# Turning P by DMA transposes instead of on TensorE, in a fused cross-attention, self-attention and feed-forward kernel

## The chip, the cores and the metric
One Trainium2 chip; the kernel runs on all 8 cores, each with 16 of the 128 batch rows, with no traffic between the cores. The metric is the device time in microseconds of the slowest core, smaller is better.

## What is computed
A perceiver block on x (128 x 32 x 256) and a context (128 x 257 x 256). Cut to the part that the change touches:
```
q = rmsnorm(layernorm(x) @ Wq + bq) * qn_w        # 16 heads of 128
k = rmsnorm(ctx @ Wk + bk) * kn_w                 # 4 heads of 128, each shared by 4 heads of q
v = ctx @ Wv + bv
p = softmax(q k^T / sqrt(128) + mask)             # 32 queries, 257 keys
x = x + (p v) @ Wo
x = x + self_attention(layernorm(x))              # not touched
x = x + feed_forward_with_experts(layernorm(x))   # not touched
```
The kernel computes its matrix products from f16 pairs: a value is split into a high half (rounded) and a low half (what is left), and a product is the sum of three terms.

## The kernel before
`cross_attention` goes over tiles t of four batch rows (128 rows of x) and in each over i = 0 to 3, so that row j = 4t + i. I call one pass over i a step. Every engine runs its own in-order queue, with semaphores between them; the order of work in a step is written out by hand in each engine's `tile` function, and it is a software pipeline: in the step of row j, K and V of row j are projected, the scores and the softmax of row j - 1 are made, and P V of row j - 2 is summed. On top of it, step 0 turns the tile's Q and the normed x (L836 to L844), step 1 projects the next tile's Q (L820), step 2 projects with Wo (L815) and squares and sums the next Q (L490, L682), step 3 norms it on GpSimd (L392).

In one step, before the change:
- TensorE: turns P of row j - 2 (`P0`, `P1`, eight 128x128 f32 transposes, L766) and its ends (`Pe`, L771), projects K1, turns K, projects V0, the four score matmul groups (L792), V1, the sums (L802 to L813), the extra work of this step, and K0 of the next row.
- ScalarE: the high halves of P (L445), the squares of K (`square_k`), the high halves of K, V0, the context (L473), the four exponentials (L480), one piece of the weight stream for later stages in rows 0 to 9 (`stream.high`, L485), V1, the squares of Q, the high half of the output (L500), in step 0 the four high halves of Q (L506).
- VectorE: bias of K0, the low halves of P (L598), bias of K1, low halves of K, scale, mask and minimum of the scores (L633), K's norm (L639), reciprocal and scale for P (L645, L647), the low halves of V (L650, L656), `stream.low` (L659), in step 2 the residual from Wo (L673), the Q sums and q_ms, in step 0 the low halves of Q, in step 1 the bias of the four Q parts (L712), the low half of the output (L718).
- GpSimd: copies the last key into kT (`k_end`, L359), which the scores wait for, then k_ms and k_r (L369, L371), the low half of the context (L375), the scaling of P (L380) and its last column in three pieces (L384 to L387). In step 2 it multiplies Q by the norm weights (`weigh_q`, L322), in step 3 it makes q_r (L394) and norms Q (`norm_q`, L328).
- SP issues the loads: the context row, a piece of the stream, v_end. It waits for little, and runs about two steps ahead.

PSUM banks are given out by `BankCount` in the order of `order_t` (three banks for turns) and `order_m` (two for projections); a `None` keeps a slot free.

Of the kernel before, what the change touches and what calls it, by code (L numbers as in the profile page):

```python
# [30 lines left out]
SE = 257  # L31
KT = 2
# [101 lines left out]
def cross_attention(nc, io, sb_x, w, stream, tiles):  # L134
# [5 lines left out]
    with ExitStack() as ctx:  # L140
# [15 lines left out]
        kT = [sb(f"kT{n}", [P, 2, XKV, SE], F16) for n in range(2)]  # L156
# [4 lines left out]
        p_fs = [sb(f"p_f{n}", [P, XKV, SE]) for n in range(2)]  # L161
        p_f = p_fs[0]
# [18 lines left out]
        q_sq = sb("q_sq", [P, XH * XD])  # L181
# [12 lines left out]
        kn, bv = s_n[:, 0, 0:XD], flat(p_f)[:, XKV * XD:2 * XKV * XD]  # L194
# [10 lines left out]
        c_hi, v_hi, k_sqd, exp_done, o_hi, q_sqd, kT_hi, pT_hi, qT_hi, nT_hi = (  # L205
            sem(n) for n in ("c_hi", "v_hi", "k_sqd", "exp_done", "o_hi", "q_sqd", "kT_hi", "pT_hi", "qT_hi", "nT_hi"))

        c_lo, k_rs, k_end, p_nd, p_end_hi, p_ends, n_rs, q_rs, q_wd = (
            sem(n) for n in ("c_lo", "k_rs", "k_end", "p_nd", "p_end_hi", "p_ends", "n_rs", "q_rs", "q_wd"))

        k_msd, k_nd, p_scd, n_msd, n_xd, q_msd, q_nd = (
            sem(n) for n in ("k_msd", "k_nd", "p_scd", "n_msd", "n_xd", "q_msd", "q_nd"))
# [8 lines left out]
        def order_t(t, i):  # L221
            j = row(t, i)
            out = []
            out += ["P0", "P1", "Pe"] if has(j - 2) else [None] * 3
            out += ["K0", "K1"] if has(j - 1) else [None] * 2
            out += ["E"] if j == 0 else []
            if i == 0:
                out += ["Q0", "Q1", "Q2", "Q3"] if has_tile(t) else [None] * 4
            if i == 0:
                out += ["X"] if has_norm(t + 1) else [None]  # L230
            return out + ([None] if i == 3 else [])

        def order_m(t, i):
# [5 lines left out]
            out += ["W", None] if i == 2 and has_tile(t - 1) else []  # L239
# [22 lines left out]
        def _(sp):  # L262
# [5 lines left out]
            sp.dma_start(w["wqk"][:], spread(io["qn"])).then_inc(kvb_in, 16)  # L268
            sp.dma_start(kn, spread(io["kn"])).then_inc(kvb_in, 16)
# [24 lines left out]

# [18 lines left out]
        def _(pool):  # L313
            by_head = lambda ap, half: ap[:, half * XH // 2 * XD:(half + 1) * XH // 2 * XD].rearrange("p (h d) -> p h d", h=XH // 2)

            def weigh_q(t, half):

                pool.wait_ge(m_read, projs.emptied(t, 1, f"Q{2 * half + 1}"))
                pool.wait_ge(weighed, 1)
                if has_tile(t):  # L320
                    pool.wait_ge(t_fill, turns.filled(t, 0, "Q3"))
                pool.tensor_tensor(by_head(q_w, half), by_head(q_b, half), w["wqk"][:].unsqueeze(1).broadcast_to([P, XH // 2, XD]),  # L322
                                   ALU.mult).then_inc(q_wd, 1)

# [14 lines left out]
            def tile(t):  # L339
                for i in range(BT):  # L340
# [36 lines left out]
                    if has(j - 1):  # L377
                        p_f, ends = p_fs[(j - 1) % 2], p_end[:, 0:XKV * XR].rearrange("p (k r) -> p k r", k=XKV)
# [21 lines left out]
        def _(act):  # L400
            def square_q(t, half):
# [3 lines left out]
                wait(act, q_msd, t + 1)  # L405
                act.activation(q_sq[:, at], q_b[:, at], ACT.Square).then_inc(q_sqd, 1)
# [13 lines left out]
            def high_turned(t, i, name, out, src):  # L420

                act.wait_ge(t_fill, turns.filled(t, i, name))
                return act.activation(out, src(bank_t[turns.bank(t, i, name)][:]), ACT.Copy)  # L423

            def tile(t):
                for i in range(BT):
# [37 lines left out]

                    if has(j):
# [1399 lines left out]
```

## Time and profile before
| | us |
|---|---|
| median of 3 runs | 578.82 (577.39 to 586.37) |
| the profiled execution | 579.63 |
| its span, slowest core (core 2) | 577.2 |
| spans of the 8 cores | 571.5 to 577.2 |
| mean granted TensorE clock, core 2 | 0.878 |

All times of rows are microseconds from the start of core 2's span, in the profiled execution; a mean is given in ns. The bracket at the end of a timeline row is the idle time of the engine just ahead of it and what ended it.

### The profile page before, as it was taken

Reading aid. Unit: us, or ns where it says so; the run is one execution under the profiler, and the core shown is the slowest. Engines: PE = TensorE matmul, PEld = TensorE weight load, DVE = VectorE, ACT = ScalarE, POOL = GpSimd, SP = SyncE. Lnnn points to the kernel's source line nnn. Section 1 sums busy time; section 2 is a strip of 40 time slices with the busy share of each in tenths; the row PEclk is TensorE's granted clock in tenths of the full one; section 3 lists DMA queues with packets and bytes.
Section 4 is the critical chain, followed back from the end, with each engine's and each line's share of the span. In section 5 each row is a group of like instructions: output and inputs, shape, how many; then the busy total and the mean of one; then the engine's idle time right before and its main releaser. Section 6 shows DMA issues by size and latency. Waiting matters only on the chain. (4 is left out here: it accounts for less than half of the span.)

```text
span 577.2 us, 8642 instructions; the slowest of 8 cores (571.5 to 577.2 us)
## 1 busy us (share of the span) xinstructions
PE 430.1 (75%) x3070; PEld 255.3 (44%) x3070; DVE 390.8 (68%) x729; ACT 292.4 (51%) x754; POOL 267.7 (46%) x251
## 2 busy tenths in 40 slices
PE   1275797799987999878998773667748766579995
PEld 0021444455654556545565542345535444335532
DVE  6456678777876785866846439698998994266222
ACT  3233746755765646657645114455665554235440
POOL 4147237844459245482412146464676443115431
PEclk9686899989998999989997597697988877669997
DMA  8733011112202003000000033111222110000001
GB/s 204 200 70 110 12 47 57 57 56 57 57 2 56 20 1 113 19 2 3 8 1 1 0 124 101 31 45 56 72 79 74 33 32 22 11 1 0 1 0 36
DMA packets 24218, 27.00 MB, mean 47 GB/s; under 512 B 2672, under 2 KB 19792, under 8 KB 23904
## 3 DMA queue, kind: packets, MB, share of 16 engines
q1 hardware_dynamic: 24176, 26.46, 16.1%
q8 instruction: 24, 0.39, 0.3%
q14 instruction: 18, 0.15, 0.1%
HBM read 24.65 MB, written 1.80 MB: 46 GB/s over the span
## 5 line engine op out<-in xcount | busy, mean ns | idle before, releaser
L748 PE MATMUL proj<-wkv_hl,c_hl 128*128 128x512 f16 x384 | 100.6, 402 | 8.9 <-DVE v_hl L532 4.8
L748 PEld LDWEIGHTS proj<-wkv_hl,c_hl 128*128 128x128 f16 x384 | 36.9, 102 | 48.8 <-issue 16.7
L369 POOL TENSOR_SCALAR k_ms<-k_ss 128x8 f32<-128x8 f32 x16 | 3.1, 196 | 98.9 <-ACT k_sq L412 98.6
L795 PE MATMUL score<-kT,qT 128*128 128x257 f16 x192 | 31.8, 309 | 20.7 <-issue 10.1
L380 POOL TENSOR_TENSOR p_f<-p_f,p_scl 128x1028 f32<-128x1028 f32 x16 | 30.4, 1899 | 33.0 <-DVE p_scl L647 33.0
L1272 PE MATMUL a_proj<-a_wqkv,nT 128*128 128x512 f16 x144 | 37.4, 405 | 10.3 <-DVE nT L1225 5.3
L412 ACT ACTIVATE k_sq<-k_b 128x128 f16<-128x128 f32 x128 | 37.7, 303 | 14.0 <-DVE k_b L543 14.0
L633 DVE CUSTOM_DVE_ANT_0 s_n<-score,mask_all 128x257 f32<-128x257 f32 x64 | 25.6, 424 | 26.9 <-PE score L795 26.4
L480 ACT ACTIVATE p_f<-s_n,s_min 128x257 f32<-128x257 f32 x64 | 31.9, 500 | 14.1 <-DVE s_min L633 13.8
L748 PE MATMUL proj<-wq_hl,nT 128*128 128x512 f16 x96 | 25.6, 424 | 16.6 <-DVE a_rot_q L712 11.5
L1492 POOL TENSOR_TENSOR m_h<-m_hf,m_h 128x512 f16<-128x512 f32 (+1 forms) x18 | 21.2, 1193 | 34.3 <-ACT m_h L1521 34.2
L423 ACT ACTIVATE late<-turn 128x512 f16<-128x512 f32 x32 | 17.8, 595 | 37.0 <-PE turn L740 36.6
L810 PE MATMUL sum<-late,v_hl 128*128 128x128 f16 x384 | 34.3, 229 | 1.3 <-DVE pT_end L601 1.3
L795 PEld LDWEIGHTS score<-kT,qT 128*128 128x128 f16 x192 | 16.8, 106 | 38.4 <-DVE kT L538 12.5
L1019 POOL TENSOR_TENSOR a_s<-a_s,a_pscl 128x512 f32<-128x512 f32 x8 | 9.1, 1140 | 51.8 <-DVE a_pscl L1216 51.8
L639 DVE TENSOR_TENSOR k_n<-k_b,k_r 128x1024 f32<-128x1024 f32 x16 | 27.4, 1712 | 5.5 <-POOL k_r L371 5.5
L1293 PE MATMUL a_proj<-a_wo,a_oT 128*128 128x256 f16 x192 | 30.0, 329 | 0.7 <-DVE a_oT L1179 0.7
L1620 DVE TENSOR_TENSOR m_hf<-m_up,m_sg 128x512 f32<-128x512 f32 (+1 forms) x18 | 12.1, 688 | 26.0 <-PE m_up L1700 10.9
L1001 POOL TENSOR_TENSOR a_qks<-a_qk,a_rot_q 128x512 f32<-128x512 f32 x16 | 27.3, 1723 | 3.4 <-DVE a_qk L1122 3.4
L810 PEld LDWEIGHTS sum<-late,v_hl 128*128 128x128 f16 x384 | 24.4, 102 | 8.9 <-DVE pT_end L601 1.5
L500 ACT ACTIVATE late<-sum 128x512 f16<-128x512 f32 x16 | 9.5, 596 | 36.8 <-PE sum L812 20.1
L371 POOL TENSOR_TENSOR k_r<-k_ms,minus_half 128x8 f32<-128x8 f32 x16 | 26.2, 1639 | 1.3
(232 smaller groups left out, 1131.5 us busy)
## 6 DMA issues: line engine op xcount, KB each, us to landing
c_in<-in_ctx SPq DMA_DIRECT2D x16, 256.0 KB, 2.8
w_stage<-in_a_Wqkv SPq DMA_DIRECT2D x6, 512.0 KB, 4.6
w_stage<-in_Wq SPq DMA_DIRECT2D x4, 512.0 KB, 9.5
w_stage<-in_Wo SPq DMA_DIRECT2D x4, 512.0 KB, 4.0
w_stage<-in_a_Wo SPq DMA_DIRECT2D x4, 512.0 KB, 5.8
a_v<-v_rows SPq DMA_DIRECT2D x32, 64.0 KB, 2.0
biases<-in_bq SPq DMA_DIRECT2D x1, 1024.0 KB, 12.1
biases<-in_a_b SPq DMA_DIRECT2D x1, 1024.0 KB, 5.8
```

The source lines that it names most:

```text
L371: pool.tensor_tensor(k_r[:], k_ms[:], w["minus_half"][:, 0:KT * XKV], ALU.pow).then_inc(k_rs, 1)
L380: pool.tensor_tensor(p_f[:], p_f[:], p_scl[:].unsqueeze(2).broadcast_to([P, XKV, SE]), ALU.mult).then_inc(p_nd, 1)
L412: act.activation(k_sq[:, c, k * XD:(k + 1) * XD], k_b[:, c, k * XD:(k + 1) * XD], ACT.Square, accum_out=k_ss[:, c * XKV + k:c * XKV + k + ...
L480: ins = act.activation(p_fs[(j - 1) % 2][:, k, :], s_n[:, k, :], ACT.Exp, bias=s_min[:, k:k + 1], scale=-1.0, accum_out=p_sum[:, k:k + 1])
L633: dve.tensor_tensor_reduce(out=s_n[:, k, :], in0=bank_s[k % 2][:], in1=w["mask"][:], scale=-(XD ** -0.5), scalar=3e38, op0=ALU.add, op1=AL ...
L639: dve.tensor_tensor(k_n[:].rearrange("p c (k d) -> p (c k) d", k=XKV), k_b[:].rearrange("p c (k d) -> p (c k) d", k=XKV), k_r[:].unsqueeze ...
L748: ins = pe.matmul(out[0:a.shape[-1], 0:b.shape[-1]], a, b, start=(n == 0), stop=(n == len(terms) - 1))
L795: ins = pe.matmul(bank_s[k % 2][:], qT[:, x, k, b].rearrange("p g s -> p (g s)"), kT[(i - 1) % 2][:, y, k, :], start=(n == 0), stop=(n == 2))
L810: pe.matmul(bank_o[:, k, :], v_hl[b][:, x, c, k * XD:(k + 1) * XD], pT[:, y, k, c, :], start=(c == 0 and n == 0), stop=False)
L1001: pool.tensor_tensor(qk_s[u % 2][:, 0:UH, a, :], qk[u % 2][:, 0:UH, 1 - a, :], w["rot_q"][:, 1, heads, a * ROT:(a + 1) * ROT], ALU.mult).t ...
L1272: ins = pe.matmul(out[:, 0:b.shape[-1]], a, b, start=(n == 0), stop=(n == len(terms) - 1))
L1293: ins = pe.matmul(bank_m[projs.bank(t, 0, "W")][:, 0:HID], oT[u % 2][:, a, n, g].rearrange("p b s -> p (b s)"), w["Wo"][:, b, (half(u) * U ...
```

## The change
P is split into its halves in SBUF right after its scaling: the high half by ScalarE, which waits for the scaling in its queue, the low half by GpSimd. SP then issues two DMA transposes, one per half, into one of two buffers `pT`. TensorE's P turns, ScalarE's high and VectorE's low halves from PSUM go. `Pe` stays on TensorE. There is one `p_f` where there were two. The norm weights of Q and K are held by partition, and applied when Q's turns leave PSUM, as a per-partition scale; `weigh_q` goes. The Q turns write their columns in the order b, g, s, so that they are read in one piece. V1 is projected between the second and the third score group; its high half, and the low half of V0, move with it. `stream.high` now stands behind the high half of P on ScalarE, and V0's low half ahead of K's norm, the scale of P behind V1's low half on VectorE. Both biases of K stand together; the sum of Q's first half stands ahead of `stream.low`. SP loads context row j + 3 where it loaded row j + 2.

The core of the diff:
```diff
@@ sync @@
+                    if has(j + 3):
+                        wait(sp, c_lo, j + 2)
+                        sp.dma_start(c_in[(i + 1) % 2][:], io["ctx"][j + 3].rearrange("(d p) e -> p d e", p=P)).then_inc(ctx_loaded[(i + 1) % 2], 16)
...
+                    if has(j - 1):
+                        wait(sp, o_fill, j - 2)
+                        for l, split in enumerate((p_hi, p_lo)):
+                            sp.wait_ge(split, j)
+                            sp.dma_start_transpose(out=pT[(j - 1) % 2][:, l].rearrange("p k c n -> p (k c) n"),
+                                                   in_=p_hl[:, l].rearrange("p k e -> p (k e)")).then_inc(pT_in, 16)
@@ gpsimd @@
                         pool.tensor_tensor(ends[:, :, 1], p_f[:, :, LAST], ends[:, :, 0], ALU.subtract).then_inc(p_ends, 1)
-                    if i == 2 and has_tile(t + 1):
-                        weigh_q(t, 0)
-                        weigh_q(t, 1)
+                        pool.wait_ge(p_hi, j)
+                        pool.tensor_tensor(p_hl[:, 1], p_f[:, :, 0:LAST], p_hl[:, 0], ALU.subtract).then_inc(p_lo, 1)
@@ scalar @@
-                    if has(j - 2):
-                        wait(act, o_fill, j - 2)
-                        act.wait_ge(v_saved, 16)
-                        for half in range(2):
-                            high_turned(t, i, f"P{half}", pT[:, 0, 2 * half:2 * half + 2].rearrange("p k c n -> p (k c n)"),
-                                        lambda bank: bank).then_inc(pT_hi, 1)
...
+                    for k in range(XKV):
+                        if has(j - 1):
+                            if k == 0:
+                                wait(act, p_ends, j - 1)
+                                wait(act, p_lo, j - 1)
+                            act.wait_ge(s_read, XKV * (j - 1) + k + 1)
+                            act.activation(p_f[:, k, :], s_n[:, k, :], ACT.Exp, bias=s_min[:, k:k + 1], scale=-1.0,
+                                           accum_out=p_sum[:, k:k + 1]).then_inc(exp_done, 1)
+                        if k == 1 and has(j):
+                            high_v(t, i, 1)
+
+                    if i == 2 and has_tile(t + 1):
+                        square_q(t, 0)
+
                     if has(j - 1):
+                        act.wait_ge(p_nd, j)
+                        wait(act, pT_in, 32 * (j - 1))
+                        act.activation(p_hl[:, 0], p_f[:, :, 0:LAST], ACT.Copy).then_inc(p_hi, 1)
 
                     if has(j) and j < STREAM_ROWS:
                         stream.high(act, 6 + j)
@@ vector @@
                         bias_k(t, i, 0)
+                        bias_k(t, i, 1)
 
                     if has(j - 2):
                         wait(dve, o_fill, j - 2)
-                        for half in range(2):
...
-                            low_turned(t, i, f"P{half}", pT_hi, 2 * (j - 2) + half + 1, pT[:, 1, at].rearrange("p k c n -> p (k c n)"),
-                                       pT[:, 0, at].rearrange("p k c n -> p (k c n)"), lambda bank: bank)
...
+                        if k == 1 and has(j):
+                            low_v(t, i, j, 0)
...
+                    if has(j):
+                        low_v(t, i, j, 1)
+
                     if has(j - 1):
-                        dve.wait_ge(exp_done, j)
+                        dve.wait_ge(exp_done, XKV * j)
...
+                    if i == 2 and has_tile(t + 1):
+                        sum_q(t, 0)
 
                     if has(j) and j < STREAM_ROWS:
                         stream.low(dve, 6 + j)
@@ tensor @@
                     if has(j - 2):
-                        pe.wait_ge(p_nd, j - 1)
-                        for half in range(2):
-                            turn(t, i, f"P{half}", [p_fs[j % 2][:, k, c * P:(c + 1) * P] for k in (2 * half, 2 * half + 1) for c in range(KT)])
                         pe.wait_ge(p_ends, j - 1)
                         turn(t, i, "Pe", [p_end[:]], w["ident"])
...
+                        if k == 1 and has(j):
+                            project_kv(t, i, "V", 1)
 
                     if has(j - 2):
                         pe.wait_ge(t_read, turns.emptied(t, i, "Pe"))
+                        pe.wait_ge(pT_in, 32 * (j - 1))
```

## Rows read from the trace of the kernel before
**Rows 1.** By stretch: length, PE, PEld, DVE, ACT, POOL busy, clock, DMA share, GB/s.
```profile
164.00:177.00 13.00, 11.66 (x82) 6.68 (x81) 11.74 (x24) 10.15 (x35) 6.24 (x8) 1.00 0.25 57
...
177.00:198.00 21.00, 16.35 (x96) 9.38 (x97) 13.13 (x31) 11.96 (x38) 13.80 (x14) 0.84 0.06 18
...
198.00:216.00 18.00, 17.24 (x109) 9.32 (x109) 15.12 (x29) 9.76 (x34) 6.40 (x8) 1.00 0.00 0
...
216.00:234.00 18.00, 16.67 (x132) 11.46 (x130) 11.09 (x23) 10.64 (x35) 10.14 (x10) 1.00 0.27 91
...
267.00:279.50 12.50, 11.81 (x84) 6.82 (x83) 10.51 (x23) 8.80 (x32) 5.53 (x8) 1.00 0.03 8
```

**Rows 2.** Who waited for whom, 108.6 to 308.5 us: us in total, times, longest.
```profile
PE score L795 <- issue: 10.1, 3, 3.5
```

**Rows 3.** Groups by line, 0 to 330 us: busy us, mean ns, idle before.
```profile
L375 POOL TENSOR_TENSOR c_hl<-c_in,c_hl 128x512 f16<-128x512 f32 x16 | 19.0, 1189 | 2.1 <-ACT c_hl L473 2.1
...
L740 PE MATMUL turn<-ident,p_f 128*128 128x128 f32 (+1 forms) x136 | 18.4, 275 | 6.4 <-DVE p_f L563 4.1 <-POOL p_f L380 1.3 <-DVE qT L538 1.0
...
L538 DVE TENSOR_TENSOR late<-turn,late 128x512 f16<-128x512 f32 x32 | 20.6, 684 | 4.2 <-ACT late L423 4.2
...
L322 POOL TENSOR_TENSOR a_rot_q<-a_rot_q,wqk 128x1024 f32<-128x1024 f32 x8 | 18.7, 2350 | 3.2 <-DVE a_rot_q L712 3.2
...
L394 POOL TENSOR_TENSOR q_r<-q_ms,minus_half 128x16 f32<-128x16 f32 x4 | 11.6, 2898 | 0.0
```

**Rows 4.** Timeline, step 3 to step 0 of the third tile: start us, us.
```profile
168.81 0.84 PE L795 MATMUL score<-kT,qT 128*128 128x257 f16 x6 [0.32 <-DVE kT L538]
...
179.94 3.75 POOL L328 TENSOR_TENSOR a_rot_q<-a_rot_q,q_r 128x1024 f32<-128x1024 f32 x2
...
184.15 0.22 POOL L359 COPY kT<-biases 128x8 f16<-128x8 f16 x1
...
184.48 2.92 PE L795 MATMUL score<-kT,qT 128*128 128x257 f16 x12 [3.53 <-issue]
```

**Rows 5.** Timeline, step 1 of the third tile to its step 2.
```profile
202.92 0.84 PE L795 MATMUL score<-kT,qT 128*128 128x257 f16 x6 [0.32 <-DVE kT L538]
...
205.30 2.01 DVE L639 TENSOR_TENSOR k_n<-k_b,k_r 128x1024 f32<-128x1024 f32 x1
...
206.09 1.04 ACT L125 ACTIVATE a_wqkv<-w_stage 128x1024 f16<-128x1024 f32 x1
...
208.72 1.95 DVE L131 SCALAR_TENSOR_TENSOR a_wqkv<-w_stage,a_wqkv 128x1024 f16<-128x1024 f32 x1
...
210.59 1.33 DVE L712 SCALAR_TENSOR_TENSOR a_rot_q<-proj,biases 128x512 f32<-128x512 f32 x2
...
220.40 0.84 PE L795 MATMUL score<-kT,qT 128*128 128x257 f16 x6 [0.42 <-DVE kT L538]
```

**Rows 6.** Timeline, step 0 of the third tile.
```profile
187.19 2.77 PE L748 MATMUL proj<-wkv_hl,c_hl 128*128 128x512 f16 x6
...
187.78 1.22 DVE L639 TENSOR_TENSOR k_n<-k_b,k_r 128x1024 f32<-128x1024 f32 x1
...
194.41 1.57 ACT L423 ACTIVATE qT<-turn 128x512 f16<-128x512 f32 x3 [1.30 <-PE turn L740]
```

**Rows 7.** Timeline, step 2 of the third tile to its step 3.
```profile
231.93 1.45 PE L748 MATMUL proj<-wkv_hl,c_hl 128*128 128x512 f16 x6 [0.61 <-DVE x_all L673]
...
238.96 0.84 PE L795 MATMUL score<-kT,qT 128*128 128x257 f16 x6 [0.32 <-DVE kT L538]
```

**Rows 8.** DMA issues: count, KB each, median us to landing.
```profile
c_in<-in_ctx SPq DMA_DIRECT2D x16, 256.0 KB, 2.8
...
p_f<-in_ctx_last SPq DMA_DIRECT2D x1, 16.0 KB, 14.6
```

**Rows 9.** Timeline, the end of cross attention.
```profile
317.69 1.90 POOL L380 TENSOR_TENSOR p_f<-p_f,p_scl 128x1028 f32<-128x1028 f32 x1 [9.45 <-DVE p_scl L647]
...
322.82 0.82 PE L810 MATMUL sum<-late,v_hl 128*128 128x128 f16 x6 [1.33 <-DVE pT_end L601]
```

More of the change, by code:

```diff
@@ L31 @@
 SE = 257
+KW = 272
 KT = 2
@@ L155, in cross_attention @@
         k_n = sb("k_n", [P, KT, XKV * XD])
-        kT = [sb(f"kT{n}", [P, 2, XKV, SE], F16) for n in range(2)]
+        kT = [sb(f"kT{n}", [P, 2, XKV, KW], F16) for n in range(2)]
         v_hl = [sb(f"v_hl{n}", [P, 2, KT, XKV * XD], F16) for n in range(BT)]
@@ L160, in cross_attention @@
         s_min = sb("s_min", [P, XKV])
-        p_fs = [sb(f"p_f{n}", [P, XKV, SE]) for n in range(2)]
-        p_f = p_fs[0]
+        p_f = sb("p_f", [P, XKV, SE])
+        p_hl = sb("p_hl", [P, 2, XKV, LAST], F16)
         p_sum = sb("p_sum", [P, XKV])
@@ L203, in cross_attention @@
             sem(n) for n in ("t_fill", "t_read", "m_fill", "m_read", "s_fill", "s_read", "o_fill", "o_read"))
[L205 to L212, printed above, removed]
+        c_hi, v_hi, k_sqd, exp_done, o_hi, q_sqd, kT_hi, p_hi, qT_hi, nT_hi = (
+            sem(n) for n in ("c_hi", "v_hi", "k_sqd", "exp_done", "o_hi", "q_sqd", "kT_hi", "p_hi", "qT_hi", "nT_hi"))
+        c_lo, k_rs, k_end, p_nd, p_lo, p_end_hi, p_ends, n_rs, q_rs, q_nd = (
+            sem(n) for n in ("c_lo", "k_rs", "k_end", "p_nd", "p_lo", "p_end_hi", "p_ends", "n_rs", "q_rs", "q_nd"))
+        k_msd, k_nd, p_scd, n_msd, n_xd, q_ssd, q_msd = (
+            sem(n) for n in ("k_msd", "k_nd", "p_scd", "n_msd", "n_xd", "q_ssd", "q_msd"))
+        pT_in = sem("pT_in")
         row = lambda t, i: BT * t + i
@@ L221, in order_t @@
         def order_t(t, i):
[L222 to L231, printed above, removed]
+            out = ["Pe"] if has(row(t, i) - 2) else []
+            out += ["E"] if row(t, i) == 0 else []
+            out += ["K0", "K1"] if has(row(t, i) - 1) else []
+            out += ["Q0", "Q1", "Q2", "Q3"] if i == 0 and has_tile(t) else []
+            return out + (["X"] if i == 0 and has_norm(t + 1) else [])
         def order_m(t, i):
@@ L238, in order_m @@
             out += ["V1"] if has(row(t, i)) else []
-            out += ["W", None] if i == 2 and has_tile(t - 1) else []
+            out += ["W"] if i == 2 and has_tile(t - 1) else []
             out += ["Q0", "Q1", "Q2", "Q3"] if i == 1 and has_tile(t + 1) else []
@@ L377, in tile @@
                     if has(j - 1):
-                        p_f, ends = p_fs[(j - 1) % 2], p_end[:, 0:XKV * XR].rearrange("p (k r) -> p k r", k=XKV)
+                        ends = p_end[:, 0:XKV * XR].rearrange("p (k r) -> p k r", k=XKV)
                         pool.wait_ge(p_scd, j)
@@ L418, in high_v, with high_turned @@
                 act.activation(v_hl[i][:, 0, c, :], bank_m[projs.bank(t, i, f"V{c}")][:], ACT.Copy, scale=1 / WS).then_inc(v_hi, 1)
-            def high_turned(t, i, name, out, src):
+            def high_turned(t, i, name, out, src, scale=1.0):
                 act.wait_ge(t_fill, turns.filled(t, i, name))
-                return act.activation(out, src(bank_t[turns.bank(t, i, name)][:]), ACT.Copy)
+                return act.activation(out, src(bank_t[turns.bank(t, i, name)][:]), ACT.Copy, scale=scale)
             def tile(t):
@@ L707, in tile @@
                             dve.wait_ge(bias_in, 16)
-                        wait(dve, q_wd, 2 * (t + 1))
+                        wait(dve, q_nd, 2 * (t + 1))
                         wait(dve, q_sqd, 2 * (t + 1))
@@ L838, in tile @@
                         for k in range(XKV):
-                            turn(t, i, f"Q{k}", [q_w[:, h * XD:(h + 1) * XD] for h in range(k * XG, (k + 1) * XG)])
+                            wait(pe, t_read, turns.held_before(t, i, f"Q{k}")[1])
+                            out = bank_t[turns.bank(t, i, f"Q{k}")][:].rearrange("p (b g s) -> p b g s", b=BT, g=XG)
+                            for g in range(XG):
+                                h = k * XG + g
+                                ins = pe.transpose(out[:, :, g, :], q_w[:, h * XD:(h + 1) * XD], w["ident32"][:])
+                            ins.then_inc(t_fill, 1)
                     if i == 0 and has_norm(t + 1):
```

109 lines of the change are left out of this document (43 added, 66 removed).

## The prediction
> **What bounds the kernel now.** I read the busy time by stretches first [rows 1]. The reader is to see that cross attention, which ends near 328 us (the first oT after the last sums at 322.82 [rows 9]), is a chain of sixteen steps, one per batch row, and that TensorE is busy for 90 to 96% of most of them at a full granted clock; self-attention and the feed-forward, behind it, are not touched and only move as a block. A pattern of four steps repeats: call it step 0, 1, 2 or 3 after `i`. One is different: step 0 takes 21 us with TensorE busy for 16.4, at a mean granted clock of 0.84. The list of waits says where [rows 2]: three times TensorE stands ahead of the scores, 10.1 us in all, with the releaser given only as "issue". The timeline of the crossing from step 3 to step 0 tells what it is [rows 4]: GpSimd norms Q (two operations, 3.75 us), then computes n_r, then copies the last key (`k_end`, L359) at 184.15, and the scores start at 184.48. So at three of the sixteen crossings GpSimd's queue sets the time; elsewhere it is TensorE with ScalarE and VectorE close behind. The groups by line [rows 3] give the prices, the timelines of steps 1, 0 and 2 [rows 5 to 7] give the order in which ScalarE and VectorE serve TensorE.
>
> **The removals.** TensorE's P turns: 128 transposes, 18.4 us busy in the group (the p_end turns are not in it), some 1.1 us a row [rows 3]. On ScalarE 32 high copies of P go (0.6 us each), on VectorE 32 subtractions of 684 ns (20.6 us), on GpSimd 8 weighings of 2.35 us (18.7 us). The weighings lie in step 2, where GpSimd otherwise waits, so I take nothing for them. The bank rotation changes as well, and K0 after Wo no longer waits for x_all (0.61 us a tile) [rows 7]. If all additions were hidden, the gain would be 16 x 1.1 + 3 x 0.6 = some 19 us.
>
> **The additions.** A row now needs, after the exponentials: reciprocal and p_scl, GpSimd's scaling (1.90 us [rows 9]), p_hi on ScalarE, p_lo on GpSimd, two transposes from SP's queue. p_hi is a 128x1024 copy to f16, as the stream's high copy: 1.04 us [rows 5]. p_lo is the c_lo operation twice as wide: 2 x 1.19 = 2.3 us or a little more [rows 3]; below that, the scaling of nearly the same size takes 1.9, above it, beside VectorE, up to 3.2 (k_n takes 1.22 alone and 2.01 beside GpSimd's c_lo, and I let GpSimd slow by as much) [rows 3, 5, 6]. I take 2.3.
> The transposes have no row. The nearest is c_in, also 256 KB on the same queue: 2.8 us; the slowest small DMA landed after 14.6 us, at the crowded start [rows 8]. I take 3 us, nearest to c_in, and keep up to 15. At 3 us P lands near 14 us after the scores began, while the sums that read it begin at 17 or more: hidden, save at the end of the stage. The Trainium skill, Advanced Engine Details and Errata, X-Bar Transpose (TRN2), says that such a DMA is about as fast as a plain one; by that the sum would be the one below.
>
> **One step, laid out anew.** Scores 0 and 1 start at 0; V1 now stands between them and scores 2 and 3, which end at 2.85 (0.7 + 1.3 + 0.85). s_n ends 3.3, k_n 4.55 (1.22, c_lo is over by then), low_v 5.25, p_scl 5.6, scaling 7.55 on GpSimd, p_hi 8.65. ScalarE stands from about 4.1 to 7.55, as its queue is in order, and behind p_hi wait: the stream's high copy (to 9.7), square_q(1), oT's high (0.6), in step 0 the four Q highs, and then the next step's square_k and kT. Before, the stream's high copy started 3.2 us after the scores (206.09 against 202.92) and its low copy on VectorE 5.8 after (208.72) [rows 5]; now they start at 8.65 and 9.75. GpSimd: the ends to 8.25, p_lo 8.7 to 11.0. The effect by crossing, from scores to scores:
> - Step 1 to 2, before 17.5 us [rows 5]. VectorE's Q biases stand behind the stream's low copy. Before the first began 7.7 after the scores (210.59), now at 9.75 + 1.95 = 11.7. Q0 and Q1 fill both banks by 7.9, so TensorE waits for 12.4, then Q2, Q3, K0 of 1.3 each to 16.35; VectorE: oT low and bias_k0 to 17.15; ScalarE: square_k 1.2, kT highs 1.1; last kT low, 20.2. Scores at 20.3, +2.8, for the three tiles that project Q here: +8.4. In the last tile (no Q, no stream) the chain is oT high 9.25, oT low, bias_k0 10.6, square, kT: 13.6 against 12.5 [rows 1]: +1.1.
> - Step 2 to 3, before 18.6 [rows 7]. Before, after x_all came both Q sums (2.33), q_ms, oT low, bias_k0, two P lows, kT; now one sum of 1.2 and no P low. Without a stream piece: x_all ends at 11.1, sum 12.3, bias_k0 13.9, scores at 16.9, -1.7. With one, x_all waits until 11.7: 17.9, -0.7. In the first tile there is no Wo to hide the stream: some +1.6. In the last no Q sum: -2.1. Together -2.9.
> - Step 3 to 0, before 15.7 [rows 4]. `k_end` now comes after p_lo: 11.0 + q_r 2.9 [rows 3] + norm 3.75 + 0.7 for n_r and the copy (183.69 to 184.37) and gaps, near 18.7, in the two tiles with a stream piece beside p_lo 19.4 or so. +3.8 each, three times: +11.4. The removed turn only makes TensorE wait from earlier.
> - Step 0 to 1, before 18.4. The Q highs began 9.9 after the scores (194.41) [rows 6]. The scores come from a long stand at a low clock, and V1, now ahead of scores 2 and 3, took 2.8 us there (187.19) instead of the 1.45 of a K0 at full clock [rows 6, 7]; so their end slips from 2.85 to 4.9 at worst. p_hi then ends at 10.7, stream 11.8, oT 12.4, the Q highs 12.9 on; VectorE's Q0 low only at 14.9 behind the stream's low; Q3's turn, X, Pe, K1, kT: scores at 21.7, or 19.7 with a full clock. I take +3 for each of three: +9.
> - The first row: GpSimd and VectorE orders let K0 start before k_n and the Q lows come a little earlier: -2.
> - The end of the stage: after the last scaling (317.69 + 1.9) P's turn, copies and sum led to 322.82 [rows 9]; now p_hi, p_lo (to 323.0) and a landing of 3 us: 326 to 327. +4. Nothing covers it.
> The sum: 8.4 + 1.1 - 2.9 + 11.4 + 9 - 2 + 4 = 29.0 us. The loads of the norm weights, the Q turns with a strided output, the copies with a per-partition scale and the fourth-ahead load of c_in I cost at nothing: same sizes, and early loads are hidden by a whole step. SP's queue now waits in each step for p_lo, and the next c_in and weight piece go out behind the transposes; they are needed a step later (12 us or more against 2.8 for c_in), which covers them; if not, the wait falls on ScalarE and costs what is missing.
> The profiled execution took 579.6 us with a span of 577.2; the sum is made against it, and it stands 0.8 above the median of 578.8. 579.6 + 29.0 = 608.6, against the median 608.
>
> **The rivals.**
> A. TensorE stays the bound and all new work is hidden. For it: its busy share of up to 96% in three of four steps [rows 1], ScalarE at 54 to 78%, and VectorE loses 20 us. Against: ScalarE's queue order, which shares do not show. It gives 579 - 19 = 560 us. This is the rival on the other side: the mechanism is the removed P turn in steps 1 and 2, -1.1 us and more each, and it decides if ScalarE reaches p_hi without delaying the stream's high copy by more than some 2 us, so that the Q biases are as early as now.
> B. The delays and the gains balance. The stall of ScalarE is then mostly cover that steps 1 and 2 have to spare, and only GpSimd's path (+11.4) and the end (+4) stay, against some 13 from P turns: 579 + 2, between 570 and 590.
> C. The transposes bound the kernel. p_hi of a row waits for the landing of the last row's pair, so a step is at least the pair plus 1.05 us. Steps come to 18.2 us on average in my layout, so this decides from 17 us a pair. For it: no row shows a transpose, and the upper end of 15 us a DMA would allow it; against: 2.8 us for the same bytes. At 21 us a pair the fifteen crossings grow by 4 each and the end by 17: some 680 us. At 7 us a DMA only the last tile and the end lose: 615.
> The Trainium skill, VectorE: DVE Perf Modes, The three transpose paths, gives a 128x128 block 1309 ns through the DMA crossbar; eight blocks one after the other would be, as an estimate from that page, 10.5 us a DMA and 21 a pair, rival C.
> D. That the change doesn't do what it says: nothing in the diff suggests a P turn left on TensorE; under 1 in 100, counted with B.
>
> **How the numbers follow.** My layout 0.58, A 0.12, B 0.18, C 0.12. The layout's own error is a dozen us: each crossing can be off by 1 (k_n beside c_lo +0.8, V1 at full clock -2). Its own range is 592 to 628. Faster holds A (0.12); B lies within 2% mostly, with the layout's low tail 0.17; slower is the rest, 0.71. Two per cent is about what a measurement of this kernel can tell from no change. The range reaches into B below and a mild C above: 578 to 640, leaving out A and the heavy C.
>
> **What would show it.** Right: no P turn on TensorE; p_hi on ScalarE with an idle time of over 2 us ahead of it, released by GpSimd's scaling; the Q biases released by the stream's low copy and TensorE waiting between Q1 and Q2; the stand ahead of the scores of step 0 grown from 3.5 to about 7 us, right behind `k_end`; the last sum waiting for a DMA. Wrong: ScalarE's wait short or the scores less than 17 us apart in steps 1 (A or B); TensorE's sums waiting for pT_in in each step, or p_hi waiting for it (C). The forecast falls if cross attention ends before 335 us, or after 390.

## The result, and the profile after

| | before | after |
|---|---|---|
| median, us | 582.53 (577.39 to 586.37, 4 runs) | 624.54 (622.13 to 625.47, 4 runs) |
| profiled execution, its span | 579.63, 577.2 | 625.47, 623.7 |
| spans of the 8 cores | 571.5 to 577.2 | 608.3 to 623.7 |

The change makes the kernel slower: the ratio is 1.0797, with a 95% interval of 1.0741 to 1.0853. The forecast was 608, with a range of 578 to 640; the profiled spans differ by 46.5 us where the sum said 29.0. Some executions of any of these kernels are some per cent longer, with a lower clock on part of the chip, so here and below a ratio compares only the others, and none is given where too few are left.

I first split the 46.5 us (core 2 before, core 4 after). In each core's timeline I took the start of the scores of every row, and the first projection of self-attention. A crossing is the time from the start of one row's scores to the start of the next row's. In tiles 1, 2, 3 and the last:

| crossing | before | after | sum of the differences | forecast |
|---|---|---|---|---|
| step 1 to 2 | 17.4 17.5 17.5 12.1 | 22.8 22.2 22.2 13.6 | +16.2 | +9.5 |
| step 2 to 3 | 15.9 18.6 18.6 18.0 | 17.5 17.9 16.7 15.9 | -3.1 | -2.9 |
| step 3 to 0 | 15.3 15.7 14.8 | 21.1 19.1 18.1 | +12.4 | +11.4 |
| step 0 to 1 | 17.0 18.4 17.7 | 22.0 22.3 19.5 | +10.6 | +9 |
| last step 3 to the row of no new K | 11.6 | 11.1 | -0.5 | 0 |
| first scores | 67.0 | 63.2 | -3.8 | -2 |
| last scores to self-attention | 23.9 | 26.3 | +2.4 | +4 |
| self-attention to the end | 240.1 | 252.4 | +12.3 | 0 |

Most terms stand within 2 us of the forecast. One is too small by 6.7 us (step 1 to 2), and one was not in it (+12.3).

The timeline of step 1 of the second tile, after, in the form of [rows 5]:
```profile
146.52 0.83 PE L787 MATMUL score<-kT,qT 128*128 128x257 f16 x6
...
151.53 2.76 PE L740 MATMUL proj<-wq_hl,nT 128*128 128x512 f16 x12
...
152.08 1.90 POOL L378 TENSOR_TENSOR p_f<-p_f,p_scl 128x1028 f32<-128x1028 f32 x1 [2.05 <-DVE p_scl L644]
154.01 1.06 ACT L480 ACTIVATE p_hl<-p_f 128x1024 f16<-128x1024 f32 x1 [3.32 <-POOL p_f L378]
...
154.97 1.04 ACT L126 ACTIVATE a_wqkv<-w_stage 128x1024 f16<-128x1024 f32 x1
155.14 3.32 SPq L297 DMA_TRANSPOSE late<-p_hl  x2
155.15 2.06 POOL L387 TENSOR_TENSOR p_hl<-p_f,p_hl 128x1024 f16<-128x1024 f32 x1 [0.49 <-ACT p_hl L480]
...
156.05 2.24 DVE L132 SCALAR_TENSOR_TENSOR a_wqkv<-w_stage,a_wqkv 128x1024 f16<-128x1024 f32 x1 [4.05 <-ACT a_wqkv L126]
...
157.15 1.22 POOL L357 COPY kT<-biases 128x8 f16<-128x8 f16 x1
158.21 1.28 DVE L704 SCALAR_TENSOR_TENSOR a_rot_q<-proj,biases 128x512 f32<-128x512 f32 x2
...
158.94 4.36 PE L740 MATMUL proj<-wq_hl,nT 128*128 128x512 f16 x12 [4.65 <-DVE a_rot_q L704]
...
163.14 1.46 PE L740 MATMUL proj<-wkv_hl,c_hl 128*128 128x512 f16 x6
...
165.52 0.31 ACT L409 ACTIVATE k_sq<-k_b 128x128 f16<-128x128 f32 x1 [9.02 <-DVE k_b L538]
...
168.73 0.83 PE L787 MATMUL score<-kT,qT 128*128 128x257 f16 x6 [0.41 <-DVE kT L533]
```
Read it downwards as one chain. ScalarE stands for 3.32 us, as p_hi waits for GpSimd's scaling. The stream's high copy stands behind p_hi in the same queue, its low copy on VectorE waits 4.05 us for that, Q's biases stand behind the low copy, and they begin 11.7 us after the scores (158.21 - 146.52), the forecast's number. TensorE has filled both banks with Q0 and Q1 and stands for 4.65 us, until 12.4 after the scores, as forecast. What the forecast lacks is the next row's duration: Q2 and Q3, 12 matmuls, take 4.36 us, where Q0 and Q1 took 2.76 in the same step. TensorE leaves its stand at the low clock, and runs these 1.6 us longer: for both pieces of TensorE's work the same core gives (length, PE, PEld, DVE, ACT, POOL busy, clock, DMA share, GB/s)
```profile
151.50:154.30 2.80, 2.79 (x13) 1.09 (x12) 0.47 (x3) 0.29 (x1) 2.16 (x3) 1.00 0.00 0
158.90:163.30 4.40, 4.36 (x13) 1.68 (x14) 1.28 (x2) 0.00 (x0) 0.00 (x0) 0.62 0.77 220
```
A clock of 0.50 is the lower of TensorE's two levels, 1.2 GHz, and 1.00 the upper, 2.4 GHz; 0.62 is a stretch that is mostly at the lower one. From there K0 (163.14 + 1.46) ends 18.1 us after the scores for a forecast 16.35, and the scores follow at 22.2 for 20.3.

Who waited for whom, after, 60 to 370 us (us in total, times, longest):
```profile
ACT k_sq L409 <- DVE k_b L538: 56.2, 15, 10.2
ACT p_hl L480 <- POOL p_f L378: 48.7, 16, 3.3
...
DVE a_wqkv L132 <- ACT a_wqkv L126: 23.2, 6, 4.0
...
PE proj L740 <- DVE a_rot_q L704: 14.9, 3, 5.7
PE score L787 <- issue: 14.4, 3, 6.2
PE turn L835 <- DVE qT L674: 12.7, 3, 5.0
...
PE sum L802 <- DMA late<-p_hl: 5.4, 1, 5.4
```
TensorE now waits three times for Q's biases (step 1), three times ahead of the scores of step 0 (14.4 us where [rows 2] has 10.1) and three times for Q's low halves leaving the banks (step 0). It waits once for a transpose, at the end. The crossing from step 3 to 0 of the third tile, after, in the form of [rows 4]:
```profile
194.71 0.22 PE L732 MATMUL turn<-ident,p_end 128*14 128x128 f16 x1 [1.64 <-POOL p_end L385]
...
195.15 2.06 POOL L387 TENSOR_TENSOR p_hl<-p_f,p_hl 128x1024 f16<-128x1024 f32 x1 [0.49 <-ACT p_hl L480]
197.17 3.88 POOL L391 TENSOR_TENSOR q_r<-q_ms,minus_half 128x16 f32<-128x16 f32 x1
...
199.55 2.58 PE L740 MATMUL proj<-wkv_hl,c_hl 128*128 128x512 f16 x6 [2.34 <-DVE k_b L538]
...
201.13 3.75 POOL L326 TENSOR_TENSOR a_rot_q<-a_rot_q,q_r 128x1024 f32<-128x1024 f32 x2
204.84 0.56 POOL L348 TENSOR_TENSOR n_r<-n_r,minus_half 128x1 f32<-128x1 f32 x1
205.34 0.22 POOL L357 COPY kT<-biases 128x8 f16<-128x8 f16 x1
...
205.66 1.45 PE L787 MATMUL score<-kT,qT 128*128 128x257 f16 x6 [3.54 <-issue]
```
GpSimd runs without a gap from p_lo to `k_end`, and the scores start right behind it, at half speed (1.45 for 0.83; the clock from 205.6 to 210 is 0.50). The stand ahead of them is 3.54 us here, 4.64 and 6.2 in the other two tiles, and not the 7 that I gave as a sign of being right. TensorE stands earlier in the same step, 1.64 us for the ends of P and 2.34 for K's biases, which are behind the stream's low copy on VectorE; with these it is 7.5. The end of the stage, after, in the form of [rows 9]:
```profile
349.65 1.90 POOL L378 TENSOR_TENSOR p_f<-p_f,p_scl 128x1028 f32<-128x1028 f32 x1 [4.94 <-DVE p_scl L644]
...
352.71 2.06 POOL L387 TENSOR_TENSOR p_hl<-p_f,p_hl 128x1024 f16<-128x1024 f32 x1 [0.49 <-ACT p_hl L480]
...
357.93 0.80 PE L802 MATMUL sum<-late,v_hl 128*128 128x128 f16 x6 [5.44 <-DMA late<-p_hl]
```
P_lo ends at 354.77 (352.71 + 2.06) and the sum starts 3.2 later: one landing, uncovered. The DMA issues of after, in the form of [rows 8], and its packet counts:
```profile
DMA packets 58009, 35.25 MB, mean 57 GB/s; under 512 B 36720, under 2 KB 53584, under 8 KB 57696
...
c_in<-in_ctx SPq DMA_DIRECT2D x16, 256.0 KB, 3.4
...
late<-p_hl SPq DMA_TRANSPOSE x32, 3.1
```

### The profile page after: what moved, and what is told of

Read it like the earlier page. It is cut to its first block and busy times, and to the rows that moved or that the text cites. A ratio compares the mean times of both kernels' runs of the same rounds, so it can differ in the third digit from the quotient of the medians.

```text
span 623.7 us, 8454 instructions; the slowest of 8 cores (608.3 to 623.7 us)
## 1 busy us (share of the span) xinstructions
PE 437.7 (70%) x2942; PEld 251.0 (40%) x2942; DVE 368.4 (59%) x697; ACT 291.7 (47%) x738; POOL 283.2 (45%) x259
## 2 busy tenths in 40 slices
DMA packets 58009, 35.25 MB, mean 57 GB/s; under 512 B 36720, under 2 KB 53584, under 8 KB 57696
## 5 line engine op out<-in xcount | busy, mean ns | idle before, releaser
L740 PE MATMUL proj<-wkv_hl,c_hl 128*128 128x512 f16 x384 | 106.8, 422 | 11.2 <-DVE k_b L538 8.8
L740 PEld LDWEIGHTS proj<-wkv_hl,c_hl 128*128 128x128 f16 x384 | 38.5, 106 | 55.0 <-issue 16.5
L740 PE MATMUL proj<-wq_hl,nT 128*128 128x512 f16 x96 | 32.8, 510 | 26.3 <-DVE a_rot_q L704 22.5
L787 PE MATMUL score<-kT,qT 128*128 128x257 f16 x192 | 30.6, 303 | 26.0 <-issue 14.4
L1269 PE MATMUL a_proj<-a_wqkv,nT 128*128 128x512 f16 x144 | 39.6, 425 | 10.0 <-DVE nT L1222 4.9
L469 ACT ACTIVATE p_f<-s_n,s_min 128x257 f32<-128x257 f32 x64 | 32.2, 504 | 19.9 <-DVE s_min L623 19.8
L480 ACT ACTIVATE p_hl<-p_f 128x1024 f16<-128x1024 f32 x16 | 16.9, 1057 | 48.7 <-POOL p_f L378 48.7
L387 POOL TENSOR_TENSOR p_hl<-p_f,p_hl 128x1024 f16<-128x1024 f32 x16 | 33.0, 2062 | 7.9 <-ACT p_hl L480 7.9
L787 PEld LDWEIGHTS score<-kT,qT 128*128 128x128 f16 x192 | 19.0, 107 | 42.5 <-DVE kT L533 18.2
L1290 PE MATMUL a_proj<-a_wo,a_oT 128*128 128x256 f16 x192 | 31.7, 341 | 0.7 <-DVE a_oT L1176 0.7
L740 PEld LDWEIGHTS proj<-wq_hl,nT 128*128 128x128 f16 x96 | 11.1, 123 | 46.0 <-DVE a_rot_q L704 16.4
L533 DVE TENSOR_TENSOR kT<-turn,kT 128x512 f16<-128x512 f32 x32 | 20.7, 686 | 11.7 <-ACT kT L420 11.7
```

The source lines that it names most:

```text
L387: pool.tensor_tensor(p_hl[:, 1], p_f[:, :, 0:LAST], p_hl[:, 0], ALU.subtract).then_inc(p_lo, 1)
L469: act.activation(p_f[:, k, :], s_n[:, k, :], ACT.Exp, bias=s_min[:, k:k + 1], scale=-1.0, accum_out=p_sum[:, k:k + 1]).then_inc(exp_done, 1)
L740: ins = pe.matmul(out[0:a.shape[-1], 0:b.shape[-1]], a, b, start=(n == 0), stop=(n == len(terms) - 1))
L787: ins = pe.matmul(bank_s[k % 2][:], qT[:, x, k, b].rearrange("p g s -> p (g s)"), kT[(i - 1) % 2][:, y, k, 0:SE], start=(n == 0), stop=(n ...
L1269: ins = pe.matmul(out[:, 0:b.shape[-1]], a, b, start=(n == 0), stop=(n == len(terms) - 1))
L1290: ins = pe.matmul(bank_m[projs.bank(t, 0, "W")][:, 0:HID], oT[u % 2][:, a, n, g].rearrange("p b s -> p (b s)"), w["Wo"][:, b, (half(u) * U ...
```

## The experiments

Crossings are given for core 2 (core 7 where said), in the order of the table above.

### One order on ScalarE: the stream's high copy ahead of p_hi
```diff
+                    if has(j) and j < STREAM_ROWS:
+                        stream.high(act, 6 + j)
                     if i == 2 and has_tile(t + 1):
                         square_q(t, 0)
                     if has(j - 1):
                         act.wait_ge(p_nd, j)
...
-                    if has(j) and j < STREAM_ROWS:
-                        stream.high(act, 6 + j)
```


> The changed kernel with one edit: on ScalarE the stream's high copy stands ahead of the high half of P (and its wait for GpSimd's scaling), not behind it. Theory: ScalarE's wait holds the stream's high copy, this holds the stream's low copy on VectorE, and this the Q biases, so that TensorE stands between Q1 and Q2 and then runs at a low clock. Then the crossings from step 1 to step 2 of the three tiles with Q go from 22.2-22.8 us to about 16-17, those of step 0 to 1 lose 2 us, and the kernel falls from 624 to about 600. Rival (the cost is GpSimd's path and the transposes, ScalarE's order is cover): under 5 us gained.

Measured: 590.17 us (586.2 to 607.43), ratio to before 1.0173 (1.0094 to 1.0251). Some 34 us of the 42 between the medians are gone by one statement moved up (the runs with edits were made beside executions of the kernel before, with medians of 584.87 to 586.56). Step 1 to 2 fell from 22 to 15.4, 15.8, 15.8, below the 17.5 of before; step 0 to 1 from 22.2 to 19.9. Step 1 in its timeline (core 7):
```profile
131.49 0.83 PE L787 MATMUL score<-kT,qT 128*128 128x257 f16 x6 [0.87 <-DVE kT L533]
...
135.56 1.04 ACT L126 ACTIVATE a_wqkv<-w_stage 128x1024 f16<-128x1024 f32 x1
...
136.50 5.35 PE L740 MATMUL proj<-wq_hl,nT 128*128 128x512 f16 x24
...
138.10 0.69 DVE L704 SCALAR_TENSOR_TENSOR a_rot_q<-proj,biases 128x512 f32<-128x512 f32 x1
...
139.82 1.06 ACT L483 ACTIVATE p_hl<-p_f 128x1024 f16<-128x1024 f32 x1 [3.21 <-POOL p_f L378]
...
147.28 0.83 PE L787 MATMUL score<-kT,qT 128*128 128x257 f16 x6 [0.41 <-DVE kT L533]
```
p_hi still waits 3.21 us for GpSimd, but the copy that others need is out of the way: Q's biases begin 6.6 us after the scores, and all 24 matmuls of Q run without a stand, 5.35 us. So it is less the wait that costs than its place in the queue. The low clock after the three stands goes as well (5.35 for 2.76 + 4.36). The gain is some 10 us more than I expected. Of the 34 us, 28 to 32 lie in the cross stage (self-attention starts at 340 to 342 for 369 to 372), where I had counted on 24; step 2 to 3, which I had not counted, gives 3 to 4 of them (15.5, 16.7 for 17.5, 17.9 in the first two tiles on core 7). The rest lies behind the stage, where no core of this profile is as late as cores 4 and 5 of the change.

### The copy of the last key a step earlier on GpSimd, alone and with the order above
```diff
-                    if has(j - 1):
+                    if has(j - 1) and (i or t < 1):
                         pool.wait_ge(t_read, turns.emptied(0, 0, "E"))
...
+                    if i == 3 and has(j):
+                        pool.wait_ge(s_fill, XKV * (j - 1))
+                        pool.tensor_copy(kT[i % 2][:, :, :, LAST:SE], kT_last[:, :, :, j:j + 1]).then_inc(k_end, 1)
                     if i == 3 and has_tile(t + 1):
```


> The changed kernel with one edit: GpSimd copies the last key for the first row of a tile already in step 3, ahead of q_r and the norm of Q, not behind them. Theory: the crossing from step 3 to step 0 is set by GpSimd's queue, which the low half of P made 2.1 us longer; with the copy out of it the scores come 3 to 5 us earlier, three times, and at full clock: 624 falls to about 611. The rival (the stand ahead of these scores comes from the chain of K through ScalarE and VectorE) has them stand as long, now released by VectorE: under 3 us gained.

> The changed kernel with both edits, stream's high copy first and early copy of the last key. If the two causes are apart, the gains add: some 37 us, near 587, that is the time before the change plus the end of the stage (+2 to 4) and what is left of ScalarE's wait. If one hides the other, less than the larger one plus 5.

Alone: 619.7 us (609.88 to 620.85), ratio 1.0557 (1.0517 to 1.0598). Step 3 to 0 fell from 19.6, 19.6, 18.1 to 16.2, 16.2, 13.6, but step 0 to 1 took some back, the third from 19.6 to 22.1. By its ratio it is 14 us below the change, as expected. Both: 589.19 us (587.84 to 590.43), ratio 1.0161 (1.0133 to 1.0188), no different from the first edit alone. Against it, step 3 to 0 is 3.8 to 4.5 us shorter, and step 0 to 1 is 2.4 to 3 longer (22.7, 22.9, 22.1). Why shows in the timeline of that crossing with both edits (core 7, third tile):
```profile
177.27 0.83 PE L791 MATMUL score<-kT,qT 128*128 128x257 f16 x6
177.37 3.75 POOL L326 TENSOR_TENSOR a_rot_q<-a_rot_q,q_r 128x1024 f32<-128x1024 f32 x2
...
182.00 1.64 POOL L369 TENSOR_TENSOR k_r<-k_ms,minus_half 128x8 f32<-128x8 f32 x1
...
183.68 2.17 DVE L637 TENSOR_TENSOR k_n<-k_b,k_r 128x1024 f32<-128x1024 f32 x1 [3.03 <-POOL k_r L369]
...
189.66 1.06 ACT L487 ACTIVATE p_hl<-p_f 128x1024 f16<-128x1024 f32 x1 [5.86 <-POOL p_f L378]
```
The scores no longer wait for Q's norm, but k_ms and k_r, on which K's norm waits, stand behind it in the same queue: VectorE stands 3.03 us for k_r, k_n starts 6.4 us after the scores (4.8 with the first edit alone) and p_hi 12.4 (9.8), and two thirds of what was won come back in the next row. `k_end` was only the first of GpSimd's late results. In the run with only this edit that wait is there in the first tile (1.4 us) and in the third (3.0 us, and 2.5 us come back); in the second k_n stands behind the softmax's work on VectorE and waits for nothing.

The same copy, in the kernel before:

> The kernel before the change with only the early copy of the last key. Theory: of the stand of 3.3 to 3.5 us ahead of the scores of step 0 some 2.8 go, three times, and V1 and the scores behind it run at a full clock (2.77 to 1.46 us and 2.9 to 2.0): ratio 0.975 to 0.985 to before. If GpSimd's queue only then delays k_ms, K's norm and P's scale, half of it: 0.99.

576.6 us (572.64 to 580.68), ratio 0.9933 (0.9878 to 0.9987). Step 3 to 0 fell by 2.4 to 2.8, to 12.9, 12.9, 12.3, step 0 to 1 grew to 19.8, 20.4, 18.2, and k_n waits 2.25 us for k_r there. So the wait of [rows 2] was real in the kernel before, and worth less than its 10.1 us.

### Q's norm at the head of step 3 on GpSimd, and p_hi at the step's end on ScalarE
To the first order was added, on GpSimd:
```diff
+                    if i == 3 and has_tile(t + 1):
+                        pool.wait_ge(q_msd, t + 2)
+                        pool.tensor_tensor(q_r[:], q_ms[:], w["minus_half"][:, 0:XH], ALU.pow).then_inc(q_rs, 1)
+                        norm_q(t, 0)
                     if has(j):
...
+                    if i == 3 and has_tile(t + 1):
+                        norm_q(t, 1)
                     if has(j - 1):
...
-                    if i == 3 and has_tile(t + 1):
-                        pool.wait_ge(q_msd, t + 2)
-                        pool.tensor_tensor(q_r[:], q_ms[:], w["minus_half"][:, 0:XH], ALU.pow).then_inc(q_rs, 1)
-                        norm_q(t, 0)
-                        norm_q(t, 1)
```


> The kernel with the stream's high copy first, and on GpSimd q_r and the first half of Q's norm at the head of step 3, where GpSimd stood idle for 9 us before k_ms, the second half behind the context's low half. Theory: what a2 gained at the crossing from step 3 to 0 and lost at the one from 0 to 1 (K's norm waits for k_r, which still stood behind Q's norm) was one queue; with Q's norm out of the way both fall: 3 to 0 to 13.6-14.5 us, 0 to 1 from 22.6 to at most 20, some 575 in all. Rival (the crossing from 0 to 1 is held by ScalarE's wait alone): 0 to 1 stays at 22 or more, 585.

Measured: 589.55 us over ten executions (573.38 to 595.38). By the queues it did what it should: on core 7 the crossings are 15.3 15.8 15.8, then 15.5 16.7 16.7 15.9, then 15.5 15.5 15.0, then 17.4 18.5 17.5, and its last scores start at 297.95, against 312.86 on the same core before. But cores 0 to 5 show 18.4 and 18.6 where core 7 has 15.8 and 16.7. By stretches, core 2 and then core 7 (length, PE, PEld, DVE, ACT, POOL busy, clock, DMA share, GB/s):
```profile
135.00:155.00 20.00, 19.96 (x120) 11.75 (x119) 12.15 (x25) 12.74 (x35) 9.97 (x14) 0.81 0.27 67
```
```profile
135.00:155.00 20.00, 19.59 (x144) 12.71 (x142) 14.12 (x29) 12.20 (x36) 11.81 (x12) 1.00 0.41 93
```
In the same 20 us TensorE is busy throughout on both, and core 2 gets 120 matmuls done where core 7 gets 144, at a granted clock of 0.81 for 1.00. With its stands gone TensorE is the bound in this stretch, and on six of eight cores it is given less clock: that is what holds the profiled execution (593.05). The shortest execution, 573.38 us, has a mean clock of 0.87 to 0.88 on all cores, and no core above 571.5 us. That the edit brings the lower clock is not shown. With the first edit alone, core 2 has in the same stretch
```profile
135.00:155.00 20.00, 19.59 (x141) 11.84 (x141) 14.93 (x32) 12.44 (x38) 10.55 (x11) 1.00 0.29 67
```
and the other seven cores are as busy, all at 1.00; and the kernel before keeps TensorE busy for 209.4 of the 240 us from 60 to 300 on core 2, at 0.96. The Trainium skill, TensorE: Matmul & The Clock Gate, Part 1: The HAM clock gate, tells of a peak-current limiter that takes a die to 13/16 of the clock, 81.2%. The 0.81 agrees, but not the whole die: in the profiled execution of the early norm cores 6 and 7 of the second die kept 1.00 when cores 4 and 5 did not.

P_hi then went to the end of ScalarE's step, behind oT's high copy:
```diff
-                    if has(j - 1):
-                        act.wait_ge(p_nd, j)
-                        wait(act, pT_in, 32 * (j - 1))
-                        act.activation(p_hl[:, 0], p_f[:, :, 0:LAST], ACT.Copy).then_inc(p_hi, 1)
...
                     if t == -1 and i == 0:
```


> As a4, and the high half of P is the last item of ScalarE's step, behind the high half of the output, of Q and of the next x. Theory: ScalarE's stand for GpSimd's scaling (3.3 us each row) goes and with it what stood behind it; crossings 0 to 1 fall by 2 to 4 us against a4, 1 to 2 by nothing, near 565. The transposes start later and are still hidden but for the end. Rival: the stand was cover for VectorE's chain, and nothing moves by more than 3 us in all.

590.68 us (589.84 to 592.2): no gain. On core 7 step 0 to 1 fell to 16.1, 16.2, 15.6, and step 3 to 0 grew to 18.5, 18.0, 17.2, as p_lo, and `k_end` behind it on GpSimd, came later. So both places tried for p_hi cost somebody: early, it holds ScalarE; late, it holds GpSimd. The late place together with the early `k_end` was not run.

### The new order on GpSimd in the kernel before


> The kernel before the change with only GpSimd's order changed as in a4 (q_r and half of Q's norm at the head of step 3, the other half behind the context's low half). Theory: the stand ahead of the scores of step 0 goes and nothing is handed on, unlike b1, where the crossing from 0 to 1 grew by up to 2.4 us: 0.975 to 0.985 of before. Rival: the low clock behind the stand costs nothing and only the stand goes, 0.99.

581.71 us (574.29 to 584.29), ratio 0.9948 (0.9869 to 1.0027): not told from no change, and above the 0.975 to 0.985 that I expected, though step 0 to 1 fell to 16.0 three times (from 17.0, 18.4, 17.7), and the last scores start at 304, not 313.

### Each transpose twice
Each DMA transpose is issued twice, and SP waits for each landing, so that a pair takes four landings in a row; what is computed stays the same.
```diff
+                            for again in range(2):
+                                sp.dma_start_transpose(out=pT[(j - 1) % 2][:, l].rearrange("p k c n -> p (k c) n"),
+                                                       in_=p_hl[:, l].rearrange("p k e -> p (k e)")).then_inc(pT_in, 16)
+                                sp.wait_ge(pT_in, 64 * (j - 1) + 32 * l + 16 * (again + 1))
```


> The changed kernel with each DMA transpose made twice, one after the other with a wait for each landing. Theory: the transposes are hidden but for the end of the stage, so crossings of 17 us and more stay within 0.5 us of the changed kernel's, the short one of the last tile (13.6) grows by up to 4, and the end of the stage by some 9 us. Rival C (the transposes bound the rows): each of the fifteen crossings grows by 6 us or more.

643.16 us (642.25 to 650.13). The crossings stay (22.1 22.2 22.6, 17.5 17.9 16.7, 19.1 19.1 18.1, 22.5 22.5 19.5), but for step 2 to 3 of the last tile, which grows from 15.9 to 23.6; the stage ends 13 to 21 us later by the core, 7.7 of it there and some 9.3 to 11 between the last scores and self-attention. The waits of this kernel on a DMA:
```profile
PE sum L804 <- DMA late<-p_hl: 9.4, 1, 9.4
...
ACT p_hl L482 <- DMA late<-p_hl: 5.2, 1, 5.2
```
One each, both late in the last tile. I had expected the crossing of 13.6 us to grow by up to 4; it stays, and the one behind it grows by 7.7, as TensorE stands in it ahead of the sums. The trace names no releaser, but SP, which waits for the same landings, issues its next load at 324.90, right before the sums:
```profile
324.97 0.49 PE L804 MATMUL sum<-late,v_hl 128*128 128x128 f16 x6 [4.58 <-issue]
```
The two waits of the list come behind it, p_hi's for the landings of the row before it, and the last sums'. Elsewhere even four landings in a row are hidden. That excludes rival C as a cause in the kernel as changed.

### The norm weights alone
In the kernel before, the norm weights are held by partition and applied when Q's turns leave PSUM, and `weigh_q` goes; P is turned as before.
```diff
-                    if i == 2 and has_tile(t + 1):
-                        weigh_q(t, 0)
-                        weigh_q(t, 1)
...
+                            high_turned(t, i, f"Q{k}", qT[:, 0, k].rearrange("p b g s -> p (b g s)"), lambda bank: bank,
+                                        scale=w["wqk"][:, 0:1]).then_inc(qT_hi, 1)
```


> The kernel before the change with only the part on the norm weights: no weighing on GpSimd, the product of both weights applied as a scale per partition when Q's turns leave PSUM, the Q turns written in the order b, g, s. Theory: the 18.7 us of weighings lie in time that GpSimd does not use, so every crossing stays within 0.3 us and the ratio lies in 0.99 to 1.01; at most the first scores come 1 to 4 us earlier. Rival: the strided turns or the scaled copies are slower than the plain ones, and the crossing from step 0 to 1 grows.

584.28 us (579.09 to 588.38) beside 586.06 for the kernel before. Every crossing but the last (11.0 for 11.6) lies within 0.4 us of before, and the first scores start at 64.1 for 67.0: this half of the change is worth next to nothing, as forecast.

### What the kernel before has to spare
The new order on GpSimd, the slot behind Wo freed, and the sum of Q's first half ahead of the stream's low copy:
```diff
-            out += ["W", None] if i == 2 and has_tile(t - 1) else []
+            out += ["W"] if i == 2 and has_tile(t - 1) else []
...
+                    if i == 2 and has_tile(t + 1):
+                        sum_q(t, 0)
                     if has(j) and j < STREAM_ROWS:
```


> The kernel before the change with GpSimd's order of b2, with K0 free of Wo's bank (no slot kept free behind W) and the sum of Q's first half ahead of the stream's low copy and of the residual. Theory: the crossing from step 2 to 3 falls from 18.55 to some 16.7 us in three tiles, as in the changed kernel without a stream piece, those of b2 stay: 0.98 of before. Rival: with so little idle time left the granted clock falls in the busy steps, as on six cores of a4, and takes the gain back: 0.99 to 1.00.

579.69 us (570.14 to 597.25) beside 586.06, ratio 0.9835 (0.9789 to 0.988). That is faster than the kernel before by more than its interval, if by less than 2%, and keeps P on TensorE; which of the three edits brings how much was not taken apart. Step 2 to 3 is 17.6, 17.4, 17.2 (from 18.6, 18.6, 18.0; I expected 16.7), step 0 to 1 is 16.0 in all tiles.

## Why the forecast was right in sign and too small

- **The removals.** TensorE's P turns are gone, and step 1 to 2, where they were to count, is longer all the same. With the first order it is 1.7 to 2.1 below before. The 1.1 us of a row's turns fit into that, but the other moves of the change are in it as well, and no run takes them apart.
- **p_hi holds ScalarE.** Right in mechanism and numbers: a wait of 2.3 to 3.3 us in all 16 rows (48.7 us in total), Q's biases at 11.7 and TensorE's restart at 12.4 after the scores. The edit that moves only this order gives most of the time back.
- **Step 1 to 2, the term that failed.** I charged Q2 and Q3 at 1.3 each after TensorE's stand. They take 4.36 together, at a clock of 0.62 for 1.00 ahead of the stand. I had allowed for that after the long stand of step 0 [rows 6], and not after the new one. The 1.75 us carry through to K0 and the scores, three times, 5.3 of the missing 6.7; with the stand gone (first edit) they are gone too. The last tile gives 0.4, and the first tile is 0.6 longer than the other two (on core 7 it is 22.2 as well).
- **Step 3 to 0** (+12.4 for +11.4) and **step 0 to 1** (+10.6 for +9): right within the dozen us allowed, the first by a queue that is as forecast and a stand of TensorE that comes in three pieces and not in one. p_lo takes 2.06 for a forecast 2.3; q_r takes 3.88 for 2.9 in two of the three tiles, and more than cancels that. The +11.4 itself is not what its layout gives: from the 15.7 that it starts from, crossings of 18.7, 19.4 and 19.4 are +10.4, and from the 15.3, 15.7 and 14.8 of the table +11.7.
- **Step 2 to 3** (-3.1 for -2.9) and **the end** (+2.4 for +4): right, the end being one landing of 3.1 where the turn and copies had been. The first scores start at 60.8 to 63.2 on the eight cores for 63.3 to 68.5 before, 3.6 us earlier on the mean (-2); the norm weights alone have them at 63.5 to 65.8 on three cores.
- **The transposes** land after 3.1 us for the 3 taken, near the 2.8 of c_in with the same bytes. The Trainium skill, VectorE: DVE Perf Modes, The three transpose paths, gives 1309 ns a 128x128 block; eight blocks here take 3.1 us and not the sum of eight.
- **The rivals.** A needed ScalarE to reach p_hi without holding the stream's high copy by more than some 2 us; it starts 8.5 after the scores for 3.2, and is held by 5.3. B counted on cover in steps 1 and 2, which was not there in step 1. C fell by the landings of 3.1 us and by the doubled transposes.

**The stages behind it, the term that was not there.** It is the largest of the miss, 12.3 of 17.5 us. I wrote that they only move as a block. On six cores that holds: 239.3 to 242.6 us for 238.9 to 242.4. Cores 4 and 5 take 252.4, and core 4 sets the time. The stretch from 545 to 580 us, core 5 and then core 7:
```profile
545.00:580.00 35.00, 33.19 (x165) 15.98 (x165) 17.79 (x39) 14.65 (x25) 9.62 (x8) 0.77 0.00 0
```
```profile
545.00:580.00 35.00, 33.59 (x187) 17.83 (x186) 18.31 (x35) 18.09 (x31) 14.36 (x12) 0.99 0.00 1
```
TensorE is equally busy, and the clock is 0.77 for 0.99; over the whole of these stages it is 0.77 on core 4 and 0.86 on core 7. The kernel before shows such cores too: of its four executions two are near 578 and two at 586 us, and among those made beside the edits the longer ones have one to three pairs of neighbouring cores some 10 us above the rest. In each of the four executions of after, one to three cores have a span above 618. Whether the change makes this more likely is open; the work there is not touched, and no run here separates the two. The slowest core without it, core 2, has a span of 615.1, 8.9 above the forecast's 577.2 + 29.0.

## What to carry to other kernels

A wait costs by what stands behind it in its queue, not by its length: before adding one to an in-order engine, list what follows, and put ahead of it what other engines read soonest. When a wait is taken off a queue that is late as a whole, look for its next late result: moving `k_end` won 2.4 to 4.5 us a tile, and in the kernel before and with the first edit two thirds of that came back one row on. And charge what follows a new stand of TensorE at the low clock.

## What I had not expected of the hardware

- The twelve matmuls behind a stand of 4.65 us take 4.36 us, against 2.76 for the twelve ahead of it, at a clock of 0.62 for 1.00.
- Eight blocks of 128x128 f16 in one DMA transpose land in 3.1 us, while the transposes raise the packets from 24218 to 58009, those under 512 B from 2672 to 36720, and with each transpose made twice to 91802 and 70512. c_in, on the same queue, takes 3.4 us to land for 2.8 before [rows 8], but 3.0 with the transposes doubled, so that their number doesn't explain it.
- TensorE that is busy for 19.96 of 20 us is granted 0.81 on one core, where one busy for 19.59 us has 1.00 in the same run. Where the clock falls, the shorter queues are worth less: with the early norm core 7 reaches its last scores 15 us before those of the kernel before, and the median gains nothing over the first edit. What makes it fall is open.
- `k_end`, a copy of 128x8, takes 1.22 us beside VectorE's stream piece (157.15) and 0.22 alone (205.34).
